# Pair walks of a graph network: one wait a step on TensorE, 16-bit list entries, one-hots behind the addition, sums cleared by ScalarE

### Which function is being tuned?

```python
h = relu(layernorm(x))
x = x + segment_sum((h @ W)[src] * norm[:, None], dst, N)          # layer 0: walk 0
...                                                                # layer 1: attention over edges
h = relu(layernorm(x))                                             # layer 2, H = h, E = edge_attr_256
msg_fwd  = concat([H[heads], E], 1) @ W_fwd.T + b_fwd              # summed by tail: walk 2
msg_back = concat([H[tails], E], 1) @ W_back.T + b_back            # summed by head: walk 3
agg = segment_sum(concat([msg_fwd, msg_back]), concat([tails, heads]), N) / counts
x = x + layernorm(leaky_relu(agg) + H) * ln_w + ln_b
...
def step(mat, t):                                                  # layer 3: a chain of row rotations
    i, j, theta = t
    ri, rj = mat[i], mat[j]
    mat = mat.at[i].set(cos(theta) * ri - sin(theta) * rj)
    return mat.at[j].set(sin(theta) * ri + cos(theta) * rj), None
x = x + relu(layernorm(x)) @ scan(step, eye(256), (src, dst, edge_weight)).T
```

### What does the change do?

TensorE's step waits for the one-hots alone; the wait for the pair's arrival moves to VectorE, ahead of each one-hot, and the wait for the freed bank is implied by the order on VectorE. One-hots are made as many steps ahead as there are banks (two in walks 0 and 3, four in walk 2), each behind the addition that frees its bank, where before they were made three steps ahead and ahead of the addition. List entries have 16 bits, and one load of a 32-bit word serves two steps. ScalarE clears the sums in five pieces, from a zero of one column that is broadcast.

```diff
-PAIR_LEAD = 3
+PAIR_LEAD = 4
+ZERO_PIECES = 5
...
-    k.pair_list = sb("pair_list", [1, PAIR_STEPS + PAIR_LEAD], I32)
+    k.pair_words = sb("pair_words", [1, (PAIR_STEPS + PAIR_LEAD) // 2], I32)
+    k.pair_list = k.pair_words[:, :].bitcast(mybir.dt.uint16)
...
-        self.s_mat = sb(name + "s", [P, slots, 2, P])
+        self.s_mat = sb(name + "s", [P, banks, 2, P])
...
         def at(base, s):
-            if s not in held:
-                held[s] = eng.value_load(self.list[0:1, bass.ds(base + s, 1)], min_val=0,
-                                         max_val=((PAIRS - 1) << NODE_BITS) + NODE_TILES)
-            w = held[s]
-            pair, tile = w >> NODE_BITS, w & ((1 << NODE_BITS) - 1)
+            if s // 2 not in held:
+                held[s // 2] = eng.value_load(self.words[0:1, bass.ds((base + s // 2 * 2) // 2, 1)], min_val=0,
+                                              max_val=(((PAIRS - 1) << NODE_BITS) + NODE_TILES) * ((1 << 16) + 1))
+            w = held[s // 2] >> (16 * (s % 2))
+            pair, tile = (w >> NODE_BITS) & 511, w & ((1 << NODE_BITS) - 1)
...
+    def one_hots(self, dve, base, s, pair, nodes):
+        dve.wait_ge(self.arrived, pair + 1)
+        self.nc.vector.scalar_tensor_tensor(
+            self.s_mat[:, s % self.banks, :, :], self.k.iota[:, :].unsqueeze(1).to_broadcast([P, 2, P]), col(self.n128, base + s),
+            nodes.to_broadcast([P, 2, P]), ALU.add, ALU.is_equal).then_inc(self.s_ready, 1)
+
+    def zero(self, act, acc):
+        self.nc.scalar.copy(self.zero1[:, :], self.k.upper[:, 0:1]).then_inc(self.zero1_ready, 1)
+        act.wait_ge(self.zero1_ready, 1)
+        piece = acc.shape[1] // ZERO_PIECES
+        for n in range(ZERO_PIECES):
+            self.nc.scalar.copy(acc[:, n * piece:(n + 1) * piece], self.zero1[:, :].to_broadcast([P, piece])).then_inc(self.added, 1)
...
     def add(self, dve, acc, base, s, tile):
         dve.wait_ge(self.summed, base + (s + 2))
-        dve.wait_ge(self.added, base + (s + self.banks))
+        dve.wait_ge(self.added, base + (s + ZERO_PIECES))
...
     def sum(self, pe, base, s, pair):
-        pe.wait_ge(self.arrived, pair + 1)
         pe.wait_ge(self.s_ready, base + (s + 1))
-        pe.wait_ge(self.added, base + (s + 1))
...
 # in each of the three walks, here the third
             def _(act):
+                walk.zero(act, k.acc2)
                 rot.act_begin(act)
...
-                nc.vector.memset(k.acc2[:, :], 0.0).then_inc(walk.added, walk.banks)
...
                     _, tile = at(i * U, u)
-                    one_hot(i, u + PAIR_LEAD)
                     walk.add(dve, k.acc2, i * U, u, tile)
+                    one_hots(i, u + walk.banks)
```

More of the change, by code:

```diff
@@ L307, in walk_lists @@
         prow = sb("wl_prow", [1, PAIR_STEPS], F32)
-        list2, releases2, n128_2 = sb("wl_list2", [1, PAIR_STEPS + PAIR_LEAD], I32), sb("wl_releases2", [1, PAIR_RING + PAIRS], I32), sb("wl_n128_2", [P, PAIR_STEPS + PAIR_LEAD], F32)
+        list2, releases2, n128_2 = sb("wl_list2", [1, PAIR_STEPS + PAIR_LEAD], mybir.dt.uint16), sb("wl_releases2", [1, PAIR_RING + PAIRS], I32), sb("wl_n128_2", [P, PAIR_STEPS + PAIR_LEAD], F32)
         e_idx = sb("wl_e_idx", [P, B], I32)
@@ L646, with __init__ @@
     RELAY_LAG = 4
-    def __init__(self, nc, k, sb, ps, sem, name, width, row, banks, slots=4):
-        self.nc, self.k, self.width, self.row, self.banks, self.slots = nc, k, width, row, banks, slots
-        self.list, self.releases, self.n128 = k.pair_list, k.pair_releases, k.pair_n128
+    def __init__(self, nc, k, sb, ps, sem, name, width, row, banks):
+        self.nc, self.k, self.width, self.row, self.banks = nc, k, width, row, banks
+        self.words, self.releases, self.n128 = k.pair_words, k.pair_releases, k.pair_n128
         self.rows = sb(name + "rows", [P, PAIR_RING, 2, row])
-        self.s_mat = sb(name + "s", [P, slots, 2, P])
+        self.s_mat = sb(name + "s", [P, banks, 2, P])
+        self.zero1, self.zero1_ready = sb(name + "zero1", [P, 1]), sem(name + "zero1_ready")
         self.acc_ps = [ps(f"{name}acc{i}", [P, 512]) for i in range(banks)]
@@ L724, in sum @@
         for j in range(2):
-            last = self.nc.tensor.matmul(self.acc_ps[s % self.banks][:, 0:self.width], self.s_mat[:, s % self.slots, j, :],
+            last = self.nc.tensor.matmul(self.acc_ps[s % self.banks][:, 0:self.width], self.s_mat[:, s % self.banks, j, :],
                                          flat[:, bass.ds(slot * (2 * self.row) + j * self.row, self.width)],
@@ L886, in _ @@
             def _(dve):
-                nc.vector.memset(k.acc[:, :], 0.0).then_inc(walk.added, walk.banks)
                 link = Chain(dve, rot.chain_s)
@@ L890, in _, with one_hots @@
                 at, fresh = walk.entries(dve)
-                def one_hot(i, s):
+                def one_hots(i, s):
                     pair, _ = at(i * U, s)
[L894 to L900, removed]
+                    walk.one_hots(dve, i * U, s, pair, k.ids[:, 0, bass.ds(pair * 2, 2)].unsqueeze(2))
+                for s in range(walk.banks):
+                    one_hots(0, s)
                 def step(i, u):
@@ L905, in step @@
                     _, tile = at(i * U, u)
-                    one_hot(i, u + PAIR_LEAD)
                     walk.add(dve, k.acc, i * U, u, tile)
+                    one_hots(i, u + walk.banks)
                 rot.beside(dve, U, lambda i, fill: rot.dve_batch(dve, link, i, fill), step)
                 rot.dve_end(dve, BESIDE)
-                dve.wait_ge(walk.added, PAIR_STEPS + walk.banks)
+                dve.wait_ge(walk.added, PAIR_STEPS + ZERO_PIECES)
             @block.scalar
             def _(act):
+                walk.zero(act, k.acc)
                 rot.act_begin(act)
@@ L1516, in _, with one_hots @@
                 at, fresh = walk.entries(dve)
-                def one_hot(i, s):
+                def one_hots(i, s):
                     pair, _ = at(i * U, s)
-                    dve.wait_ge(walk.arrived, pair + 1)
                     slot = pair & (PAIR_RING - 1)
                     slot = slot if isinstance(slot, int) else slot.with_bounds(min_val=0, max_val=PAIR_RING - 1)
[L1523 to L1526, removed]
+                    walk.one_hots(dve, i * U, s, pair, sources[:, bass.ds(slot * 2, 2), W:W + 1])
                 def step(i, u):
@@ L1531, in step @@
                     _, tile = at(i * U, u)
-                    one_hot(i, u + PAIR_LEAD)
                     walk.add(dve, k.acc2, i * U, u, tile)
-                for s in range(PAIR_LEAD):
-                    one_hot(0, s)
+                    one_hots(i, u + walk.banks)
+                for s in range(walk.banks):
+                    one_hots(0, s)
                 rot.beside(dve, U, lambda i, fill: rot.dve_batch(dve, link, i, fill), step)
-                dve.wait_ge(walk.added, PAIR_STEPS + walk.banks)
+                dve.wait_ge(walk.added, PAIR_STEPS + ZERO_PIECES)
                 link.n = rot.base + BESIDE * rot.chained
@@ L2105, in _ @@
                         _, tile = at(i * U, u)
-                        one_hot(i, u + PAIR_LEAD)
                         walk.add(dve, k.acc2, i * U, u, tile)
-                dve.wait_ge(walk.added, PAIR_STEPS + walk.banks)
+                        one_hots(i, u + walk.banks)
+                dve.wait_ge(walk.added, PAIR_STEPS + ZERO_PIECES)
+            @block.scalar
+            def _(act):
+                walk.zero(act, k.acc2)
             @block.tensor
@@ L2220 @@
         setattr(k, name, nc.dram_tensor(name, shape, F32).ap())
-    k.walk_list = nc.dram_tensor("walk_list", (1, PAIR_STEPS + PAIR_LEAD), I32).ap()
+    k.walk_list = nc.dram_tensor("walk_list", (1, PAIR_STEPS + PAIR_LEAD), mybir.dt.uint16).ap()
     k.walk_releases = nc.dram_tensor("walk_releases", (1, PAIR_RING + PAIRS), I32).ap()
```

### Where does the old version spend its time?

How to read it: one execution, slowest core, us unless ns; L and a number is a source line. 1 busy time by engine, 2 the same in 40 slices (tenths; PEclk the granted TensorE clock), 3 DMA queues, 4 the chain that set the end, 5 groups by cost and what they waited for, 6 DMA issues and landing times. The chain is left out here.

```text
span 7639.8 us, 132878 instructions
## 1 busy us (share of the span) xinstructions
PE 5305.0 (69%) x18728; PEld 3148.1 (41%) x18729; DVE 4704.5 (62%) x11140; ACT 1483.8 (19%) x4734; POOL 4199.7 (55%) x4498
## 2 busy tenths in 40 slices
PE   3500077676644799999999945778776888888644
PEld 3500055555433455555555532222235444444433
DVE  8987755555544677777777734444444666565455
ACT  0000000000011466666666610000002000000111
POOL 0000577777555577777777657777764666666100
PEclk9999588888877799999999968999998999999876
DMA  0000433333366566666666686666653666566111
GB/s 34 0 0 2 119 96 97 96 96 97 108 192 197 172 194 194 194 193 194 192 192 195 185 244 172 193 194 192 194 167 92 180 170 181 167 169 169 48 58 62
DMA packets 703799, 1086.57 MB, mean 142 GB/s; under 512 B 105809, under 2 KB 538517, under 8 KB 703462
## 3 DMA queue, kind: packets, MB, share of 16 engines
q0 software_dynamic: 224144, 644.50, 29.3%
q1 hardware_dynamic: 479446, 440.05, 20.2%
HBM read 924.81 MB, written 159.98 MB: 142 GB/s over the span
## 5 line engine op out<-in xcount | busy, mean ns | idle before, releaser
L725 PE MATMUL p_acc<-p_rows,p_s 128*128 x5376 | 2232.1, 557 | 457.1 <-SPq L691 243.8
L725 PEld LDWEIGHTS p_acc<-p_rows,p_s 128*128 128x128 f32 x5376 | 1022.1, 202 | 1565.7 <-issue 1500.1
L715 DVE TENSOR_TENSOR sums<-sums,p_acc 128x512 f32 (+1 forms) x1344 | 801.3, 596 | 696.3 <-PE p_acc L725 674.4
L1494 POOL DMA_INDIRECT p_rows<-tab_h,p_rows x782 | 758.1, 969 | 481.1 <-DMA p_rows<-tab_sorted 275.1
L1151 POOL DMA_INDIRECT sums<-tab_kv,p_idx x832 | 832.3, 1000 | 334.6 <-issue 210.9
L1286 PE MATMUL p_d<-p_wd,p_ea 65*128 65x512 f32 x1664 | 957.7, 659 | 0.0
L2081 POOL DMA_INDIRECT p_rows<-tab_h,p_idx x782 | 776.2, 993 | 298.1 <-issue 279.3
L880 POOL DMA_INDIRECT p_rows<-tab_y,p_idx x782 | 753.7, 964 | 305.8 <-issue 242.8
L1185 DVE TENSOR_TENSOR p_qk<-p_sq,sums 128x256 f32<-128x256 f32 x832 | 352.4, 424 | 358.8 <-PE p_sq L1291 184.6
L632 POOL DMA_INDIRECT tab_sorted<-sums,p_pidx x416 | 436.4, 1049 | 203.4 <-issue 97.5
L632 POOL DMA_INDIRECT tab_sorted<-sums,n_pidx x371 | 388.3, 1047 | 286.2 <-DMA sums<-in_e_rows 156.0
(11 more groups left out here) (402 smaller groups left out, 7396.1 us busy)
## 6 DMA issues: line engine op xcount, KB each, us to landing
sums<-in_e_rows SPq DMA_DIRECT2D x787, 129.0 KB
p_rows<-tab_sorted SPq DMA_DIRECT2D x391, 258.0 KB
p_rows<-in_e_rows SPq DMA_DIRECT2D x391, 256.0 KB
p_ea<-in_ea_t SPq DMA_DIRECT2D x832, 32.5 KB
sums<-tab_kv,p_idx POOLq DMA_INDIRECT x832
tab_kv<-sums SPq DMA_DIRECT2D x7, 1792.0 KB, 8.9
n_x<-tab_x SPq DMA_DIRECT2D x14, 896.0 KB, 6.4
p_rows<-tab_y,p_idx POOLq DMA_INDIRECT x782
```

What stands on the lines that cost most here:

```text
L715: self.nc.vector.tensor_tensor(sums, sums, self.acc_ps[s % self.banks][:, 0:self.width], ALU.add).then_inc(self.added, 1)
L725: last = self.nc.tensor.matmul(self.acc_ps[s % self.banks][:, 0:self.width], self.s_mat[:, s % self.slots, j, :], flat[:, bass.ds(slot * ( ...
L1494: pool.indirect_dma_start(out=walk.rows[:, u, j, 0:D], out_offset=None, in_=k.tab_h, in_offset=bass.IndirectOffsetOnAxis(ap=walk.rows[:, u ...
```

### How long did it take before?

| | |
|---|---|
| time, median of 3 | 7647.1 us (7645.15 to 7649.09) |
| profiled execution | 7641.49 us; its span 7639.8 us |
| TensorE (PE) busy | 5305.0 us, 69% |
| VectorE (DVE) busy | 4704.5 us, 62% |
| GpSimd (POOL) busy | 4199.7 us, 55% |
| ScalarE (ACT) busy | 1483.8 us, 19% |
| gathers of walk 0, first to last start | 940.5 to 2008.6 us |
| gathers of walk 2 | 4617.7 to 5700.1 us |
| gathers of walk 3 | 5888.3 to 7090.5 us |

### What did the forecast say?

GpSimd's gathers were taken to bound walks 0 and 2, TensorE and its exchange with VectorE walk 3. The terms, 15 + 15 - 3, gave about 27 us off 7647: 7620 us, range 7565 to 7665.

### Faster or slower?

Slower: a run takes 1.5% more time than it did.

The changed kernel took 7761.1 us (median of four runs, 7757.9 to 7766.9) against 7646.1 us (four runs too, hence not quite the time given above): a ratio of 1.0154, 95% interval 1.0136 to 1.0171. It is slower by 115 us, where 27 us of gain were forecast. The profiled execution took 7766.85 us, its span is 7765.2 us.

A forecast was written before the change was run, and what follows sets the result against it.

The forecast's parts named there:

- VectorE's issue gaps should shrink by about half, mostly off the path: Walk 0: VectorE's 204.1 us of issue gaps before the one-hots about halve, mostly off the path; 15 us counted as gain.
- The chain is about 0.49 us longer; I take 0 to 10 us for it: Walk 3: the chain from sum to addition to one-hot to next sum lengthens by about 0.49 us, costing 0 to 10 us.
- The other side: Walks 0 and 3: one-hot exposed in a fifth of 896 steps, 90 us cost against 30 gained; slower by over 0.2%: 0.16.
- Taking waits off TensorE gives little: Walk 3: TensorE waited only 9.4 us for additions; VectorE's 86.5 us of arrival waits mostly fell beside a busy TensorE.
- Nothing in walk 2: Walk 2: no gain counted, since clearing by ScalarE takes as long there as clearing by VectorE did.
- VectorE starts walk 3 earlier: 15 us: Start of walk 3: with ScalarE clearing, VectorE starts near 5895 and not 5911, a gain of 15 us.
- The prediction's other 15 us: Walk 0: 15 us of gain out of the 63.0 us that GpSimd waited for TensorE.

### Why was the prediction wrong?

**The main cause: the list load came to stand between the addition and the one-hot, in a loop that two banks couldn't hide.** In walks 0 and 3 one-hots are made only two steps ahead, one for each of two banks. The changed kernel took 7761 us against 7646. With nothing altered but that the list word was loaded ahead of the addition, it took 7654 us, the time of before (ratio 1.0002, interval 0.9993 to 1.0012). With the one-hots made ahead of the addition again it took 7643 us. A sum needs its one-hot, the one-hot now came behind the addition of two steps earlier, and in every second step VectorE idled 0.65 us between the two for a register load of 305 ns and the decoding behind it. In the middle of walk 3, two steps took 4.46 us for 3.60 us of matmuls. That two banks were too few is argued from this; more banks in walks 0 and 3 were not tried.

**"VectorE's issue gaps should shrink by about half, mostly off the path."** The prediction counted the idle time ahead of the one-hots in walk 0 and called it harmless. The size was nearly right: it fell from 204.1 to 113.3 us, since one load serves two steps. "Off the path" is the step that failed. The fewer gaps that were left cost more in the loop than all of them had beside it: with the load moved out of the way, the 113.3 us in walk 0 became 2.8 (38.4 us stood ahead of the additions instead) and its gathers spanned 27 us less, the 146.1 us in walk 3 became 0.2 and its gathers spanned 73 us less. Which engine has slack in a stage says nothing of an operation that is moved into its exchange with another.

**"The chain is about 0.49 us longer; I take 0 to 10 us for it."** This is the chain from a sum to its addition, the next one-hot and the next sum. It was named, but the term was mis-sized (the sum has 3 us for it): it left out the load and TensorE's decoding and so found it hidden. Walk 3's gathers spanned 83 us more, walk 0's 43 us more, and with the one-hots made ahead of the addition again and the rest of the change kept the kernel took 118 us less. The one-hot alone costs much less: with the load out of the way and the one-hot still behind the addition, the kernel took 11 us more than with the old order, and walk 3's gathers spanned 21 us more, walk 0's 2 us.

**The other side, 7705 us by the one-hot of 0.49 us exposed in a fifth of the steps.** This is the way to a slower kernel that the prediction named and thought unlikely. Its direction held and its loop was the right one, but not its term: the load, not the one-hot, made the loop too long.

**"Taking waits off TensorE gives little."** With the new order it gave less than nothing. TensorE works out the pair of a step at its first use. With the arrival wait gone, that came behind the wait for one-hots, where the next sum waits for it: 6720 register operations at the matmul's line against 4032 with the wait put back, and in the middle of walk 3 0.45 us from one-hot to matmul against 0.24. Putting back that wait, which can hold nothing up, on top of the whole change took the time from 7761 to 7726 us.

**The arrival wait on VectorE had no price in the prediction.** It cost about 42 us (7726 us with the wait on both engines, 7685 with it on TensorE alone in walks 0 and 2), 32 us of them in walk 0, whose VectorE stands still for 113.3 us in the changed kernel until pairs arrive; before, it could go on with the rotation's work. How long it stands there isn't what that costs: with the load moved ahead of the addition it waited 124.8 us there, and walk 0 was 16 us longer than before. With the old order, moving the arrival wait to VectorE cost 28 us (7643 against 7615), TensorE's decoding included, which moved with it. These costs don't add up to the loss: moving the load, moving the arrival wait, or restoring the order each brought 77 to 118 us. That each of them lengthens the same loop explains it, but the sharing was not measured.

**"Nothing in walk 2."** Missed: ScalarE's clearing shortened walk 2 by 24 us, since GpSimd's first gather took 26.2 us under VectorE's clearing and 1.0 us under ScalarE's. The rest of the change cost walk 2 some of that back: its gathers spanned 1066.6 us, and 1055.9 with VectorE's arrival wait moved back to TensorE in walks 0 and 2. Order and load alone didn't move it (1065.5 and 1066.4 us).

**"VectorE starts walk 3 earlier: 15 us."** The start moved as forecast: from the first gather to the walk's first matmul it took 11.3 us in place of 27.5. Between two runs that differ in the clearing alone it brought nothing to the end of the walk: with order and arrival wait undone, the first matmul came 15.2 us after the first gather with the clearing on ScalarE and 27.7 us with it on VectorE, and the walk's gathers spanned 1201.3 and 1200.9 us. The 12.5 us are given back little by little: counted from the first gather, the additions are ahead by 13 us at the 10th, 10 at the 100th, 7 at the 200th and under 1 at the 400th. What takes them back was not settled. With the old order but without TensorE's arrival wait the gathers spanned 1191.1 us, 11 us less than before, in the one execution that was profiled. The prediction's other 15 us, a part of the 63.0 us that GpSimd waited for TensorE in walk 0, didn't come either: that wait rose to 100.0 us.

### What carries over to other kernels?

Before an operation is put behind another in a loop between two engines, list all that the sequencer does for it, register loads and decoding too: with the old order 150.2 us of idle "issue" stood ahead of walk 3's one-hots and the kernel took the time of before, and behind the addition 146.1 us of it cost that walk 73 us. Load and decode a step's list entry ahead of the wait that the engine stands in anyway; here that one line was worth 107 us on VectorE, and on TensorE an added wait that forced it was worth 35 us. A wait taken off one engine isn't saved if another that has work to do must stand in it: here that cost about 42 us.

### What did the runs show of the hardware that wasn't expected?

A register load from the list in SBUF took 302 to 305 ns (median) on the sequencers of TensorE and VectorE, and half as many loads of 16-bit entries in place of 32-bit ones moved nothing by themselves (ratio 0.9997).

VectorE's clearing of 128x25600 values (21.39 us) coincided with a gather of 26.22 us in walk 2 in both traces that have it there, while the six traces with the clearing on ScalarE show at most 1.2 us; yet in walk 3 of the kernel before, gathers of 0.94 to 0.95 us ran all through the same clearing. The Trainium skill, on the page "SBUF — State Buffer", section "Who interferes with whom", says that a VectorE instruction with at most one SBUF input, outside the modes that use two ports, doesn't contend with GpSimd. Walk 3's gathers agree with that. Walk 2's 26.22 us don't, if the clearing is what held the gather. Moving the clearing to ScalarE did away with the long gather, and that is measured; how the clearing would hold it isn't shown. In walk 2 the gather had begun 3.67 us ahead of the clearing, when one of 0.95 us would have been over. What sets the two walks apart was not tried.
